# Loading the down-projection weights one 128-row chunk at a time instead of two

## The diff under test

A transfer now brings one chunk (256 KB) in place of two (512 KB). The first four chunks of a stage are asked for in four transfers at the place of the former two. In the down loop, chunk `m + 4` is asked for after every chunk `m`, into the slot that `m` has left; before, chunks `m + 3` and `m + 4` were asked for after every odd `m`. The loads use four semaphores instead of two. In stage 0 the transposes and the stores are spread in the same way; their waits on each other stay as they are.

```diff
-                    for m in (0, 1):
-                        emit_wd(s, m)
+                    for k in range(4):
+                        emit_wd(s, k)
...
-            def emit_wd(s, j):
-                ji = s * (MCH // 2) + j
-                half = j % 2
-                w = [("pe", mil.get(("down_m", s, 2 * j - 3), mil.get(("down_done", s - 1), 0))),
+            def emit_wd(s, k):
+                w = [("pe", mil.get(("down_m", s, k - 4), mil.get(("down_done", s - 1), 0))),
                      ("sps0", mil.get("prep_stores0", 0)), ("sps1", mil.get("prep_stores1", 0)),
                      ("sb8", mil.get("dump_wdb", 0))]
-                par = str(ji % 2)
-                P.do("scalar", lambda q, j=j, half=half: q.dma_start(
-                    out=wdb[:, half * 2 * E:(half + 1) * 2 * E].rearrange("p (c e) -> p c e", c=2),
-                    in_=wdT_s[2 * j * 128:(2 * j + 2) * 128, 0:E].rearrange("(c p) e -> p c e", p=128)),
+                par = str(k % 4)
+                P.do("scalar", lambda q, k=k: q.dma_start(
+                    out=wdb[:, (k % 4) * E:(k % 4 + 1) * E],
+                    in_=wdT_s[k * 128:(k + 1) * 128, 0:E]),
                     inc="sd" + par, amt=16, waits=w)
...
                     mil["down_m", s, m] = P.c["pe"]
-                    if m % 2 == 1 and (m + 3) // 2 < MCH // 2:
-                        j2 = (m + 3) // 2
+                    if m + 4 < MCH:
                         if s == 0:
-                            for k in (2 * j2, 2 * j2 + 1):
-                                emit_wdt(k, extra=[("pe", mil["down_m", 0, 2 * j2 - 3])])
-                                emit_wdst(k)
+                            emit_wdt(m + 4, extra=[("pe", mil["down_m", 0, m])])
+                            emit_wdst(m + 4)
                         else:
-                            emit_wd(s, j2)
+                            emit_wd(s, m + 4)
```

More of the change, by code:

```diff
@@ L748, in emit_wgu_set @@
                 mil["wgu_set_sv", gi] = ("svp" + par, P.c["svp" + par])
-            def emit_wd(s, j):
-                ji = s * (MCH // 2) + j
-                half = j % 2
-                w = [("pe", mil.get(("down_m", s, 2 * j - 3), mil.get(("down_done", s - 1), 0))),
+            def emit_wd(s, k):
+                w = [("pe", mil.get(("down_m", s, k - 4), mil.get(("down_done", s - 1), 0))),
                      ("sps0", mil.get("prep_stores0", 0)), ("sps1", mil.get("prep_stores1", 0)),
                      ("sb8", mil.get("dump_wdb", 0))]
-                par = str(ji % 2)
-                P.do("scalar", lambda q, j=j, half=half: q.dma_start(
-                    out=wdb[:, half * 2 * E:(half + 1) * 2 * E].rearrange("p (c e) -> p c e", c=2),
-                    in_=wdT_s[2 * j * 128:(2 * j + 2) * 128, 0:E].rearrange("(c p) e -> p c e", p=128)),
+                par = str(k % 4)
+                P.do("scalar", lambda q, k=k: q.dma_start(
+                    out=wdb[:, (k % 4) * E:(k % 4 + 1) * E],
+                    in_=wdT_s[k * 128:(k + 1) * 128, 0:E]),
                     inc="sd" + par, amt=16, waits=w)
-                mil["wd_dma", s, j] = ("sd" + par, P.c["sd" + par])
+                mil["wd_dma", s, k] = ("sd" + par, P.c["sd" + par])
             def ffn(s):
@@ L836, in ffn @@
                     w = [(("spt" + str(m % 2), mil["wdt", m]) if s == 0
-                          else mil["wd_dma", s, m // 2]), ("ve", mil["hmul", s, m])]
+                          else mil["wd_dma", s, m]), ("ve", mil["hmul", s, m])]
                     if m == 0:
```

## The computation

```python
q, k, v = jnp.split(x @ W_qkv.T + b_qkv, 3, axis=-1)       # blocks of 64 tokens, 16 heads of 64
x = _layernorm(x + softmax(q @ k.T) @ v @ W_out.T + b_out)
gate = jnp.einsum('bsd,hd->bsh', x, wg)                     # wg, wu: 3072 x 1024
up = jnp.einsum('bsd,hd->bsh', x, wu)
h = jax.nn.silu(gate) * up
x = _layernorm(x + jnp.einsum('bsh,dh->bsd', h, wd))        # wd: 1024 x 3072
```

## Where the time went without the edit

| | before |
|---|---|
| time, median of 3 runs (all) | 2712.39 us (2705.21, 2712.39, 2818.6) |
| profiled execution: time, span of the slowest core | 2704.86 us, 2703.3 us |
| TensorE matmuls busy, share of the span | 1978.2 us, 73% |
| VectorE, ScalarE busy | 797.1 us, 467.6 us |
| gate and up matmuls (L789) busy | 664.3 us |
| down matmuls (L844) busy | 347.8 us |
| `wdb<-wdT_s` on the chain that ended last | 4.9% |
| `wdb<-wd_nat` on that chain | 2.1% |
| loads `wdb<-wdT_s` | 84 of 512 KB, median 3.7 us to landing |

### One profiled run, no edit

One profiled execution on the slowest core, in us unless ns is written; L12 is line 12 of the kernel. 1 busy time (PEld: TensorE's weight loads), 2 busy tenths in 40 slices (PEclk: granted clock), 3 DMA queues, 4 the chain that ended last, 5 costly groups with the idle time before them and its releaser, 6 DMA issues.

```text
span 2703.3 us, 27108 instructions; the slowest of 8 cores (2685.9 to 2703.3 us)
## 1 busy us (share of the span) xinstructions
PE 1978.2 (73%) x10416; PEld 996.7 (37%) x10560; DVE 797.1 (29%) x1282; ACT 467.6 (17%) x867; POOL 67.0 (2%) x111
## 2 busy tenths in 40 slices
PE   1567229766897669966797679966798578967795
PEld 0433204224443335424443335433443244434342
DVE  2544001053212441143322441143321532133411
ACT  0111101012210212012211112012210122112210
POOL 1100000100000000000000000000000000000000
PEclk9967659967898679978799679978799679978798
DMA  9999995620153003510053002510043102420033
GB/s 168 169 111 126 220 234 157 143 90 32 42 164 106 16 32 94 156 47 32 21 159 121 28 16 90 161 62 32 16 144 121 47 16 86 151 75 16 24 117 109
DMA packets 258830, 253.55 MB, mean 94 GB/s; under 512 B 88608, under 2 KB 221744, under 8 KB 258128
## 3 DMA queue, kind: packets, MB, share of 16 engines
q1 hardware_dynamic: 216576, 121.65, 17.8%
q0 software_dynamic: 19280, 86.11, 14.0%
q10 hardware_dynamic: 22848, 44.05, 4.8%
HBM read 216.13 MB, written 56.62 MB: 101 GB/s over the span
## 4 chain that ended last, share of the span: by engine, by line
PE 57%; DVE 14%; SPq 9%; DMA 9%; issue 4%; another core or an unknown queue 3%; ACT 3%; DVEq 0%; POOL 0%; ACTq 0%; POOLq 0%
PE ps L789 24%; SPq L289 8%; PE ps L392 8%; PE ps L844 7%; PE ps L582 5%; DMA wdb<-wdT_s 5%; PE ps L426 3%; PE ps L475 3%; PE ps L469 3%; DMA wdb<-wd_nat 2%; SPq L263 2%; DVE attnT L542 2%; DVE x L867 1%; DVE diag L511 1%
## 5 line engine op out<-in xcount | busy, mean ns | idle before, releaser
L789 PE MATMUL ps<-x1T,wgu 128*128 128x512 bf16 x3008 | 664.3, 381 | 103.8 <-DMA wgu<-wuT_s 99.0
L789 PEld LDWEIGHTS ps<-x1T,wgu 128*128 128x128 bf16 x3072 | 301.4, 98 | 465.0 <-issue 107.2
L844 PE MATMUL ps<-wdb,hT 128*128 128x512 bf16 x1504 | 347.8, 384 | 53.4 <-DMA wdb<-wdT_s 24.7
L807 DVE TENSOR_TENSOR hT<-silu,ps 128x512 bf16<-128x512 bf16 x192 | 132.1, 688 | 741.5 <-PE ps L789 632.3
L392 PE MATMUL ps<-xT,RWqkv 128*128 128x256 bf16 x2048 | 254.4, 291 | 1.5 <-DVE xT L373 1.5
L844 PEld LDWEIGHTS ps<-wdb,hT 128*128 128x128 bf16 x1536 | 146.3, 98 | 255.0 <-issue 96.5
L392 PEld LDWEIGHTS ps<-xT,RWqkv 128*128 128x128 bf16 x2048 | 199.4, 104 | 53.8 <-issue 1.7
L426 PE MATMUL ps<-RWqkv,xT 128*128 128x512 bf16 x496 | 142.0, 433 | 88.8 <-DVE vtok L438 59.8
L801 ACT ACTIVATE silu<-ps 128x512 bf16<-128x512 f32 x192 | 114.6, 597 | 519.6 <-PE ps L789 519.5
L582 PE MATMUL ps<-RWout,aoT 128*128 128x512 bf16 x480 | 169.0, 513 | 47.0 <-ACT expb L482 24.4
L400 ACT ACTIVATE qkT<-ps,bqkvT_s 128x256 bf16<-128x256 f32 x256 | 121.1, 473 | 277.2 <-PE ps L392 277.2
(11 more groups left out here) (71 smaller groups left out, 1135.1 us busy)
## 6 DMA issues: line engine op xcount, KB each, us to landing
wgu<-wgT_s SPq DMA_DIRECT2D x64, 768.0 KB, 4.9
wgu<-wuT_s SPq DMA_DIRECT2D x64, 768.0 KB, 6.9
wdb<-wdT_s ACTq DMA_DIRECT2D x84, 512.0 KB, 3.7
xf<-x POOLq DMA_DIRECT2D x16, 1024.0 KB, 5.2
y<-x POOLq DMA_DIRECT2D x16, 1024.0 KB, 5.5
x<-wqkv POOLq DMA_DIRECT2D x24, 512.0 KB, 10.0
wg_nat<-wg POOLq DMA_DIRECT2D x1, 6144.0 KB, 63.5
wu_nat<-wu POOLq DMA_DIRECT2D x1, 6144.0 KB, 120.6
```

What stands on the lines that cost most here:

```text
L789: P.do("tensor", lambda tn, wi=wi, k=k, mi_=mi_, boff=boff, pair=pair: tn.matmul(pair[:, wi * 512:(wi + 1) * 512], wgu[:, boff + wi * (KCH ...
L807: P.do("vector", lambda v, m=m, pair=pair: v.tensor_tensor(hT[:, m * 512:(m + 1) * 512], silu2[:, (m % 2) * 512:(m % 2 + 1) * 512], pair[: ...
L844: P.do("tensor", lambda tn, m=m, l=l, half=half, wslot=wslot, coff=coff: tn.matmul(psl[l][:, half * 512:(half + 1) * 512], hT[:, m * 512 + ...
```

## A guess before measuring

The prediction took TensorE's waits for down weights as the limit in stages 1 to 7: about 21 us back there plus 2 us in stage 0, 23 us off some 2709 us, gave 2686 us, range 2674 to 2703 us.

## Timing with the edit

The kernel now needs 0.87% less time.

The changed kernel is faster by about 0.9%: the ratio to the kernel before is 0.9913, with a 95% interval of 0.988 to 0.9946. Of a time near 2709 us that is 23.6 us (14.6 to 32.5). Some executions, of either kernel, run with a lower clock on one die and up to 8% longer; the ratio leaves them out, the plain medians of all runs (2710.52 and 2712.16 us) don't. The profiled execution took 2676.33 us, with a span of 2674.8 us.

What follows compares the result with a forecast made beforehand.

Steps and rivals of the forecast that it cites:

- The main mechanism: Down loops, stages 1 to 7: TensorE and `wdb` loads take turns; asking earlier recovers about 21 of 24.7 us of waits.
- Three chunks of cover for half the bytes: Down loops, stages 1 to 7: asking for chunk m + 4 after chunk m gives 5.4 us of cover for half the bytes.
- A whole pair's 4.69 us fits into 5.4 us: Start of down loops, stages 1 to 7: even a whole pair's 4.69 us load fits into the new 5.4 us cover.
- the last ones of this stage: Loop starts, stages 1 to 7: the waits not recovered stay there, where the last gate and up weights still come in.
- A loop has little else to lose: Down loops, stages 1 to 7: 24 chunks at half of 3.63 us are 43.6 us, leaving little beyond 24.7 us of waits.
- What follows the loops waits for them alone, so the sum stands: After the down loops: what follows waits only for them, so 21 + 2 = 23 us comes off the whole time.
- Stage 0: Stage 0's down loop: transpose chain left alone, only the first refill starts 1.8 us sooner; given 2 us of gain.
- The rival: Stage 0's down loop: single transposes no longer overlap, 20 at 5.9 us each, some 55 us longer, 2740 us in all.

## Afterwards

### Why the prediction was right, and where two errors cancelled

I forecast 23 us off and 2686 us, within 2%; measured were 23.6 us by the ratio (14.6 to 32.5). The main mechanism held, but the sum came out through two errors that offset each other. That 23 and 23.6 us lie so close is luck: between the two profiled executions the cores' mean fell by 29.6 us, and the interval of the ratio is 18 us wide.

**Main cause.** In stages 1 to 7 TensorE hardly waits for the down weights any more. The waits fell from 24.2 us to 1.9 us a core (mean of 8), and the seven down loops from 328.5 to 295.2 us; gate and up loops stayed within 0.1 us. Most of it comes from letting a chunk start on its own 256 KB: with transfers cut in two but requests and pairwise waits left as before, the loops took 323.0 us; with each chunk then waiting for itself alone, still at the old request times, 302.3 us, and the kernel had a ratio of 0.9871 to the one before, no slower than the full change. The earlier request without the finer wait gave 310.5 us. So beyond the cut the finer wait is worth 20.7 us of the loops by itself (323.0 to 302.3) and 15.3 us on top of the earlier request (310.5 to 295.2); the earlier request is worth 12.5 us by itself (323.0 to 310.5) and 7.1 us on top of the finer wait (302.3 to 295.2). Of those last 7.1 us the fronts took 4.7 us back (1214.1 to 1218.8 us), and the times of the two kernels don't differ beyond their intervals.

**"Three chunks of cover for half the bytes" was right as a sum and half right as a cause.** I laid the gain on the earlier request. A wait before was for both chunks of a pair, although the second isn't needed until a chunk later. Waiting for each alone gives the second 5.2 us instead of 3.5 us without any earlier request, and a chunk's 256 KB, still asked for at the old times, land in 2.9 us at the median, against 3.7 us for 512 KB, inside the 3.5 us that the first chunk always had. Asking earlier helps the first chunk, but under a pairwise wait the second still has only 3.5 us: enough in the middle of a loop, not at its start. The Trainium skill, "DMA: Bandwidth & Descriptors", section "Anatomy of one DMA", puts a fixed part of about 2.0 us beside the part that grows with the bytes, for transfers issued by GpSimd; these are issued by ScalarE, and the medians before and changed, 3.7 and 2.6 us, give an estimate of about 1.5 us for the fixed part (3.7 - 2 x 1.1), a rough one, since the two kernels don't ask at the same times. The trace agrees that half the bytes don't take half the time.

**"A whole pair's 4.69 us fits into 5.4 us" was wrong at the loop's start.** In the changed kernel the load for the first refill took 5.2 to 6.4 us there on the slowest core, for half the bytes. As the mean of stages 1 to 6 and of the cores it was asked for 2.0 us after the loop began and had landed at 7.3 us; the kernel with the finer wait at the old times asked at 3.7 us and had it at 7.5 us, and the changed kernel with stage 0 alone put back asked at 2.0 us and had it at 7.5 us too. Asking earlier brought next to nothing. The DMA engines are then bringing the next stage's second group of gate and up weights, two transfers of 768 KB issued just before the loop. In stage 2 of the changed kernel, whose loop begins at 1107.10 (start us, us, then the issue):

```profile
1106.23 0.36 SPq L740 DMA_DIRECT2D wgu<-wgT_s  x1
1106.64 0.58 SPq L740 DMA_DIRECT2D wgu<-wuT_s  x1
```

I had called them the last ones of this stage. Stage 7 has no next stage: there the same load, asked for as early, landed after 2.5 us in place of 5.3 us (means of the cores), and the loop has no break (41.7 us, against 42.1 to 43.4 us in the others on the slowest core). Of the time lost at the first refill, 1.86 us a loop before, 0.58 us is left.

**"A loop has little else to lose" was the term mis-sized: 21 us forecast, 33.3 us measured.** I took 43.6 us for a loop without waits, from the 3.63 us of 16 matmuls between two stops. That includes the end of the last matmul, which in a stream is hidden: in stage 7 of the changed kernel 192 took 41.61 us, 0.217 us each, so that 16 take 3.47 us. The 33.3 us are, mean of the cores: 22.3 us of counted waits; about 5 us for 30 fewer stops at 0.16 us each (estimate from 3.63 - 3.47 us); about 4 us because the loops before held 8.1 us at the lower clock level, 1.2 GHz, where a matmul started every 0.43 us in place of 0.22, and the changed ones none; the other 2 us for the most part in gaps under 0.15 us, which aren't counted as waits. The lower level came in 17 of the 56 loops before (8 cores, 7 stages), always 9.5 to 9.7 us after the loop's start, where the stop at the first refill comes to its end: these 17 lost 2.8 us in that stop on the mean, the other 39 lost 1.4 us. The later stops of a loop didn't bring it. The Trainium skill, "TensorE: Matmul & The Clock Gate", section "Wait — 56ns, not 53.3ns?", gives 215.7 ns from one 512-column matmul to the next at the full clock; the trace's 217 ns agrees.

**"What follows the loops waits for them alone, so the sum stands" was the second error.** The seven fronts between the loops, the attention parts, took 7.1 us more, 1211.7 to 1218.8 us (single cores 1209.5 to 1214.1 and 1213.7 to 1221.8). They do the same work. It isn't the added DMA issues: the kernel with the cut alone has every one of them and fronts of 1212.0 us. What differs beside it is TensorE's clock after the loop. Core 0 before and core 4 of the changed kernel after stage 2's loop, first 10 us and next 20 us (columns: stretch, its length, busy time of TensorE, its weight loads, VectorE, ScalarE, GpSimd, then granted clock, DMA share, GB/s):

```profile
1161.40:1171.40 10.00, 5.96 (x18) 1.88 (x18) 9.50 (x8) 4.55 (x9) 0.00 (x0) 0.83 0.00 0
1171.40:1191.40 20.00, 11.47 (x49) 4.93 (x50) 8.00 (x16) 4.13 (x7) 1.73 (x2) 0.78 0.27 105
```

```profile
1149.50:1159.50 10.00, 5.94 (x18) 1.88 (x18) 9.54 (x8) 4.54 (x8) 0.00 (x0) 0.83 0.00 0
1159.50:1179.50 20.00, 11.81 (x50) 4.98 (x50) 7.53 (x13) 4.14 (x7) 1.73 (x2) 0.71 0.27 105
```

Over all seven fronts the low level took 31.1 us of the first ten microseconds of each (70 us in all) before and 18.3 us changed, but 78.7 and 93.8 us of the next twenty, where TensorE has the V projection and the first scores to do. Lined up instruction by instruction, the changed fronts are 0.7 us ahead after 7 us and 0.7 us behind after 26 us, of the 1 us that each loses in all. The changed kernel with stage 0 alone put back repeats this (19.6 and 90.4 us, fronts 1219.1 us). But the time at the low level doesn't account for the length: over the first 30 us together it was 109.9 us before and 112.1 us changed, and with the earlier request and the pairwise wait only 98.8 us, with fronts of 1215.8 us all the same; and with the finer wait at the old request times, whose loops are nearly free of stops too, the fronts took 1214.1 us. What lengthens the fronts stays open.

**Stage 0** was given 2 us and shows about 1 us, inside its own spread. The reason given fits: a transpose waits for the one two chunks before it to land, that wait was left alone, and the chain of the changed kernel still goes from transfer to transfer there. The rival, that transposes asked for singly would come one after the other and lose 55 us, is refuted: with singles the loop took 65.7 us, with pairs 67.5 us, and 67.3 us with pairs put back into the changed kernel.

So: 33.3 + 1.8 us off the down loops, 7.1 us back in the fronts, and some 1.6 us in the start-up and in stage 0's gate and up loop make the 29.6 us between the two profiled executions (mean of the cores). The start of a run alone differs between cores by over 10 us, so the ratio, taken over several executions, is the better figure: 23.6 us.

### What to carry to other kernels

When a transfer carries two units of work and the consumer waits for the whole, first cut it and let each unit wait for its own part; that alone took the loops from 328.5 to 302.3 us here, with no byte and no buffer more, only two more semaphores. Then see what else uses the DMA engines where a wait remains: at the start of these loops the load shared the DMA engines with the next stage's weights, and asking 1.7 us earlier had it land at most 0.2 us earlier. Count a wait as more than its idle time (each stop cost 0.16 us more, and at the longest ones, those of the first refill, the clock fell), and read the unstalled rate from the longest unbroken stretch.

### What the runs showed that I had not expected

- The same 512 KB as two transfers of 256 KB asked for together, with the same wait, went with loops 5.5 us shorter (328.5 to 323.0 us), not far beyond the spread of the cores. That kernel, which has stage 0's part of the change too, had a ratio of 0.9955 (0.9932 to 0.9977).
- Two kernels with loops free of waits had fronts 1 us longer each, though the work is the same; a third, whose loops had few stops left, had fronts only 0.3 us longer. The cause stays open.
- In the loops of stages 1 to 7 before, the granted clock fell only at the long stop of the first refill (0.96 over a 48.3 us loop of stage 5 before); with that stop cut to 0.58 us it was 1.00 in all of them.
